# GpSimd's product with C in a selective scan, in halves of two states

## The edit

GpSimd multiplies the two halves of a step separately: `contract(v, 0)` waits for the first scan, `contract(v, 1)` for the second. Work of the experts that is due at slot 2v, which ran ahead of the whole product, now runs between its halves. `hc_done` counts halves, so its other waits count double, and TensorE waits ahead of each half of `add_y` for that half, where it waited once a step.

```diff
@@ -332,7 +332,7 @@
                 b, g = G // GROUPS, G % GROUPS
                 sp.wait_ge(s["c_out"], 16 * (b + 1))
                 if G >= CB:
-                    sp.wait_ge(s["hc_done"], NC * (G - CB + 1))
+                    sp.wait_ge(s["hc_done"], 2 * NC * (G - CB + 1))
                 src = c_dram[b % 2, g * G4:(g + 1) * G4, :].rearrange("(o r) t -> o (r t)", o=1).to_broadcast([128, W])
                 sp.dma_start(cb[:, G % CB, :], src).then_inc(s[f"c_loaded{G % CB}"], 16)
 
@@ -620,8 +620,8 @@
 
             def add_y(v, e):
                 b, (g, c) = v // STEPS, where(v % STEPS)
+                pe.wait_ge(s["hc_done"], 2 * v + e + 1)
                 if e == 0:
-                    pe.wait_ge(s["hc_done"], v + 1)
                     if b == 0 and g == 0 and c == 0:
                         pe.wait_ge(s["bt_ready"], 1)
                         pe.wait_ge(s["uT_copied"], 2)
@@ -1230,7 +1230,7 @@
             def scan(v, e):
                 at = slice(e * 2 * T, (e + 1) * 2 * T)
                 if e == 0 and v >= HS:
-                    dve.wait_ge(s["hc_done"], v - HS + 1)
+                    dve.wait_ge(s["hc_done"], 2 * (v - HS + 1))
                 dve.wait_ge(s["da_ready"], 4 * v + 2 * e + 2)
                 dve.wait_ge(s["x_made"], 2 * v + e + 1)
                 dve.tensor_tensor_scan(hs[:, v % HS, at], da[:, v % DA, at], (pG + pX)[x_bank(2 * v + e)][:, 0:2 * T], 0.0,
@@ -1377,16 +1377,17 @@
                 pool.tensor_scalar(to, at, bt[:, b % 2, j:j + 1], None,
                                    ALU.mult).then_inc(s["dT_pool"], 1)
 
-            def contract(v):
+            def contract(v, e):
                 G = v // NC
-                if v % NC == 0:
+                if v % NC == 0 and e == 0:
                     pool.wait_ge(s[f"c_loaded{G % CB}"], 16 * (G // CB + 1))
-                pool.wait_ge(s["scan_done"], 2 * v + 2)
-                if v >= HC:
+                pool.wait_ge(s["scan_done"], 2 * v + e + 1)
+                if v >= HC and e == 0:
                     pool.wait_ge(s["y_added"], v - HC + 1)
-                pool.tensor_tensor(hc[:, v % HC].rearrange("p e t a -> p e a t"),
-                                   hs[:, v % HS].rearrange("p (e a t) -> p e a t", e=2, a=2),
-                                   cb[:, G % CB].rearrange("p (e a t) -> p e a t", e=2, a=2),
+                half = slice(e * 2 * T, (e + 1) * 2 * T)
+                pool.tensor_tensor(hc[:, v % HC, e].rearrange("p t a -> p a t"),
+                                   hs[:, v % HS, half].rearrange("p (a t) -> p a t", a=2),
+                                   cb[:, G % CB, half].rearrange("p (a t) -> p a t", a=2),
                                    ALU.mult).then_inc(s["hc_done"], 1)
 
             def weighs(mb):
@@ -1449,9 +1450,10 @@
                         scale_u(v // NC + 1)
                     for x in beside:
                         x.upto(2 * st)
+                    contract(v, 0)
                     for x in moe[:b]:
                         x.upto(2 * v)
-                    contract(v)
+                    contract(v, 1)
                     for x in moe[:b]:
                         x.upto(2 * v + 1)
                     for x in beside:
```

## The computation

```python
h = tok(x)                                   # 4 images, 192 tokens, 192 features
# Mamba block, d_inner 384, 64 states:
dA = exp(dt_t[:, :, None] * A)
h  = dA * h + dt_t[:, :, None] * B_t[:, None, :] * x_t[:, :, None]
y_t = einsum('bdn,bn->bd', h, C_t)           # the change is in this product and sum
...
h = layernorm(h + mamba(h))
h = layernorm(h + moe(h))                    # sum over experts of w * ((silu(x wg) * (x wu)) wd)
```

## Baseline

| | |
|---|---|
| median of 3 runs | 675.98 us (674.72 to 676.71) |
| the profiled execution | 677.44 us, its span 675.6 us |
| busy, share of the span | PE 629.8 us (93%), DVE 509.9 (75%), ACT 485.2 (72%), POOL 491.7 (73%) |
| chain that ended last | PE 62%, DVE 14%, ACT 11%, issue 7%, POOL 4% |
| granted TensorE clock, mean | 0.985 |

### Its profile

How to read it: one execution, slowest core, us unless ns; L and a number is a source line. 1 busy time by engine, 2 the same in 40 slices (tenths; PEclk the granted TensorE clock), 3 DMA queues, 4 the chain that set the end, 5 groups by cost and what they waited for, 6 DMA issues and landing times.

```text
span 675.6 us, 13873 instructions
## 1 busy us (share of the span) xinstructions
PE 629.8 (93%) x4728; PEld 574.7 (85%) x4728; DVE 509.9 (75%) x834; ACT 485.2 (72%) x1271; POOL 491.7 (73%) x364
## 2 busy tenths in 40 slices
PE   8879999889799998899989998999989999998996
PEld 7779899788688997799978987899968888997996
DVE  2778887998788979887898979877886777745233
ACT  1577968979999788788889788788797678602110
POOL 0058796789979887789789987698888988932322
PEclk9979999999989999999999999999999999999999
DMA  7401103112134344453344434463245554324772
GB/s 239 155 24 48 48 25 98 47 49 70 48 85 127 116 103 140 118 168 114 118 144 135 138 103 127 133 179 110 90 147 149 168 165 143 106 72 149 223 241 63
DMA packets 36655, 79.83 MB, mean 118 GB/s; under 512 B 5149, under 2 KB 15882, under 8 KB 36586
## 3 DMA queue, kind: packets, MB, share of 16 engines
q1 hardware_dynamic: 35360, 78.58, 38.3%
q10 hardware_dynamic: 1226, 0.37, 0.2%
HBM read 77.95 MB, written 0.98 MB: 117 GB/s over the span
## 4 chain that ended last, share of the span: by engine, by line
PE 62%; DVE 14%; ACT 11%; issue 7%; POOL 4%; DMA 1%; ACTq 0%; DVEq 0%; POOLq 0%
PE pM L701 10%; PE pGG L674 9%; PE pXX L616 8%; PE pYY L632 8%; DVE hs L1236 7%; ACT da L930 6%; PE pGG L682 5%; PE pYY L634 4%; PE pXX L618 3%; ACT dT L943 3%; POOL hc L1387 2%; PE pF L544 2%; DVE pF L1162 2%; DMA convb<-conv_b 1%; PE pXX L610 1%
## 5 line engine op out<-in xcount | busy, mean ns | idle before, releaser
L1387 POOL TENSOR_TENSOR hc<-hs,cb 128x768 f32<-128x768 f32 x192 | 348.2, 1826 | 51.9 <-DVE hs L1236 33.1
L1236 DVE TENSOR_TENSOR_SCAN hs<-da,pXX 128x384 f32<-128x384 f32 x342 | 315.8, 945 | 80.7 <-PE pXX L618 61.2
L930 ACT ACTIVATE da<-dt,aneg 128x191 f32<-128x191 f32 x768 | 278.6, 444 | 1.6 <-DVE dt L1170 1.6
L632 PE MATMUL pYY<-idn,hc 128*128 128x128 f32 x768 | 154.7, 284 | 0.9 <-POOL hc L1387 0.7
L1399 POOL TENSOR_TENSOR hm<-hm,rwb 128x384 f32<-128x384 f32 x64 | 64.0, 1002 | 88.1 <-DVE hm L1248 84.1
L616 PE MATMUL pXX<-idn,dT 128*128 128x128 f32 x576 | 115.6, 283 | 11.8 <-DVE hs L1236 10.9
L632 PEld LDWEIGHTS pYY<-idn,hc 128*128 128x128 f32 x768 | 121.6, 201 | 2.7 <-POOL hc L1387 2.0
L943 ACT ACTIVATE dT<-uT,bt 128x384 f32<-128x384 f32 x192 | 106.6, 605 | 0.0
L634 PE MATMUL pYY<-idn,hc 128*128 128x128 f32 x384 | 105.4, 274 | 0.0
L616 PEld LDWEIGHTS pXX<-idn,dT 128*128 128x128 f32 x576 | 70.7, 142 | 37.3 <-issue 24.8
L701 PE MATMUL pM<-dn_w,hm 128*96 128x192 f32 x512 | 92.6, 327 | 1.4 <-POOL hm L1399 1.4
(11 more groups left out here) (196 smaller groups left out, 724.0 us busy)
## 6 DMA issues: line engine op xcount, KB each, us to landing
gu_w<-wgu SPq DMA_DIRECT2D x64, 384.0 KB, 3.4
cb<-c_dram SPq DMA_DIRECT2D x64, 384.0 KB, 3.7
dn_w<-wd SPq DMA_DIRECT2D x64, 192.0 KB, 2.7
rwb<-rw_dram SPq DMA_DIRECT2D x64, 192.0 KB, 3.8
xb<-x SPq DMA_DIRECT2D x4, 192.0 KB, 4.7
inw<-in_w SPq DMA_DIRECT2D x1, 576.0 KB, 5.0
out<-outb SPq DMA_DIRECT2D x4, 144.0 KB, 2.3
outw<-out_w SPq DMA_DIRECT2D x1, 288.0 KB, 7.5
```

Source lines behind the costliest of these rows:

```text
L632: pe.matmul(y_sum[c][:, 0:128], hc[:, v % HC, e, 0:TA, a], idn[:, 0:128], start=(first and a == 0), stop=(last and a == 1), is_transpose=T ...
L930: act.activation(da[:, v % DA, a * T + 1:(a + 1) * T], dt[:, b % 2, c, 1:T], ACT.Exp, scale=aneg[:, c, n:n + 1]).then_inc(s["da_ready"], 1)
L1236: dve.tensor_tensor_scan(hs[:, v % HS, at], da[:, v % DA, at], (pG + pX)[x_bank(2 * v + e)][:, 0:2 * T], 0.0, ALU.mult, ALU.add).then_inc( ...
L1387: pool.tensor_tensor(hc[:, v % HC].rearrange("p e t a -> p e a t"), hs[:, v % HS].rearrange("p (e a t) -> p e a t", e=2, a=2), cb[:, G % C ...
```

## Measured

The edit cost 0.72% of the run time.

The kernel takes 681.85 us (median of 20 runs, 677.72 to 684.23) where the kernel before takes 676.73 us (20 runs, 672.89 to 679.98). The ratio is 1.0072 (95% interval 1.0054 to 1.0090): slower by 0.7%, about 5 us. The profiled execution took 680.72 us, its span 678.9 us.

A forecast was written before the change was run, and what follows sets the result against it. The prediction took TensorE to bound the kernel where the change acts. About -0.3 us at the last image's end, perhaps -0.5 for other waits and +0.5 for delayed dT scaling gave 675.7 us, range 673.5 to 678.2.

The forecast's parts named there:

- TensorE loses almost nothing to GpSimd's product: Over all 192 steps TensorE's matmuls of y idled 0.9 us, their weight loads 2.7; earlier halves directly give at most about 3.
- two halves cost 178 ns more a step: GpSimd's two half products take about 2004 ns against 1826 whole; about 10 us more from 130 to 300, against 25 idle.
- +0.5 us that the sum has for this scaling: GpSimd's longer step delays its scaling of dT, adding 0.5 us to the time.
- -0.5 us for other waits: Waits other than those at the last image's end shrink by perhaps 0.5 us.
- the end of the last image gains up to 0.3 us: After the last weighing three halves, 3.0 us, replace two whole products, 3.59 us, so y ends up to 0.3 us earlier.
- a first half which runs in GpSimd's idle time is work hidden for free: Ahead of weighing in even slots, GpSimd's idle time hides some 1 us each, paying back much of the added 10 us.
- The strongest way to the slower side: GpSimd's dT scaling and weighing hold TensorE back by a third of the added 10 us in each middle stage, near 682.

## Review

### Why the prediction was wrong

It forecast no change, 675.7 us in a range of 673.5 to 678.2; the kernel took 681.85 us, 0.72% more than before.

- **That TensorE loses almost nothing to GpSimd's product, so little can be won: right.** Its matmuls of y idled 0.9 us before, 0.7 of that for hc, and 0.2 us after.
- **That two halves cost 178 ns more a step, 34 us in all, and that idle time absorbs most of it: nearly right.** A half took 1007 ns, and GpSimd worked 28 us more on the products. Of that, TensorE lost 0.47 us in steps 48 to 56 and 0.13 us in steps 112 to 120, at full clock, where it came to wait 0.7 and 0.6 us for GpSimd's scaling of dT. The +0.5 us that the sum has for this scaling was thus near. Its -0.5 us for other waits does not show: from step 24 on, no stretch compared between the same scans at like granted clock became shorter by more than 0.1 us.
- **That the end of the last image gains up to 0.3 us: right for y.** From the start of the last weighing to the last matmul of y it took 5.57 us before and 5.23 after. The kernel's end does not show it: with early halves, and the negation of the router's maximum given to ScalarE, the last step's first scan to the end took 82.12 us, against 82.13 before, at a granted clock of 0.98 in both.
- **That a first half which runs in GpSimd's idle time is work hidden for free: this step failed.** The prediction counted GpSimd's idle time as room for the added work, and its sum had no term for VectorE. But VectorE used one of GpSimd's pauses. In each image's router, the work that picks the experts of each token, a TENSOR_SCALAR of VectorE negates 96x2 numbers. Where GpSimd multiplies just then, it ended, in both kernels, only with GpSimd's run of products. It stands in the rows as busy time, 1.04 and 1.06 us in the routers that fall into the last two images before the change, so no view of waits shows GpSimd behind it. GpSimd's run was followed by a pause of 1.72 us, not ahead of the weighing but ahead of a product whose second scan was still to come. The early first half filled the start of that pause, and the instruction took 2.43 us in each. The scan behind it came late, TensorE waited 1.06 us for it in place of 0.19 us, and in the last image its granted clock was then 0.91 over the stretch, against 1.00. The six steps around the router took 18.62 and 19.91 us where they had taken 17.53 and 17.52.
- **The strongest way to the slower side, near 682 us, had the time by luck and the wrong main mechanism.** It let GpSimd's scaling of dT and the weighing hold TensorE back by the added work; the scaling cost the 0.6 us above, of some 5. Making only three first halves, those in the router's step of images 1 to 3, wait for their second scan, so that GpSimd pauses earlier in the routers, took nothing of that work away and brought 677.30 us, 1.0019 of before.

The main cause of the 0.7% is thus VectorE's negation of the router's maximum waiting for GpSimd's run of half products. Moved to ScalarE in the first three images' routers, it leaves the changed kernel at 1.0020 (1.0001 to 1.0038), against 1.0072; the same move changes the kernel before by nothing that can be measured (1.0011, 0.9986 to 1.0035). The 0.2% left over, some 1.4 us, is at the edge of the interval; the trace of that kernel has 0.6 us of it in steps 48 to 56 and 112 to 120, at full clock, as after the change.

How the direct loss becomes 5 us is shown in part. In the two traces the routers' stretches account for 1.09 and 2.39 us; the second has the same waits and a lower clock, so some 1.3 us of it is the clock's (an estimate from the first). At the same granted clock the loss is about 3 us: the five runs of each kernel with a clock of 0.982 have medians of 679.13 before and 682.18 after, though they were not taken side by side. Twice 1.09 us in these routers, 0.3 in the router ahead of them (steps 58 to 64, 17.40 and 17.72 us at a clock of 0.80 and 0.81) and 0.6 in steps 48 to 56 and 112 to 120 make as much. The other 2 us go with lower clocks. Over all runs with a clock on record the mean is 0.983 for the changed kernel (20 runs) and 0.989 for the kernel before (29 runs), and in both the runs with the lower clock are on the whole the longer ones. Why the changed kernel has more lost clock is not shown beyond the one router: in the window from 507 to 512 us the trace after has 0.67, but a trace in which only the router's step of images 1 to 3 was multiplied in halves has 0.66 there, at a time ratio of 1.0020.

Also open: with all products in halves, but both halves at the place and after the waits of the whole product, and VectorE negating, the kernel took 679.79 us, and that is no early start. The instruction took 1.49 to 1.66 us there, and giving it to ScalarE brought 675.38 us, 0.9995 of before. With VectorE, though, the two router stretches of the last two images were only 0.14 us longer than before; with either engine steps 48 to 56 were 1.4 us longer; and the mean granted clock was 0.986 with VectorE and 0.991 with ScalarE. So in that arrangement the added work did cost time in one place, and the trace with VectorE does not show where all 4 us went; that time rests on six runs.

### What to carry to other kernels

Before filling an engine's idle time, look for instructions of other engines that end exactly when this engine's run ends: such a wait stands as busy time, and a mean duration that is high for its shape gives it away (658 ns for 96x2 numbers, 0.17 us where GpSimd pauses). If GpSimd's work is to be made denser, try giving such a small instruction, in a serial chain, to ScalarE first: here that took the loss from 0.72 to 0.20%. And an engine's pause can be what lets another one through, even if no semaphore joins the two.

### What the runs showed of the hardware

VectorE's negation of the router's maximum, line 1283, by shape (busy us, mean ns): in the kernel before; in the kernel after; with three first halves of the changed kernel, in the routers' steps, waiting for their second scan; with all halves at the place and after the waits of the whole product; and with whole products but for those three steps in halves:

```profile
L1283 DVE TENSOR_SCALAR nmax<-top 96x2 f32<-96x2 f32 x4 | 2.6, 658 | 0.1
```

```profile
L1283 DVE TENSOR_SCALAR nmax<-top 96x2 f32<-96x2 f32 x4 | 6.0, 1502 | 0.1
```

```profile
L1283 DVE TENSOR_SCALAR nmax<-top 96x2 f32<-96x2 f32 x4 | 4.7, 1178 | 0.1
```

```profile
L1283 DVE TENSOR_SCALAR nmax<-top 96x2 f32<-96x2 f32 x4 | 5.0, 1251 | 0.1
```

```profile
L1283 DVE TENSOR_SCALAR nmax<-top 96x2 f32<-96x2 f32 x4 | 2.7, 677 | 0.1
```

One instruction, the same shape and count, has means of 658 to 1502 ns. It took 0.17 us where GpSimd was pausing, and else ended 0.02 to 0.03 us after a product of GpSimd. The Trainium skill, SBUF — State Buffer, section Who interferes with whom, has VectorE's tensor_scalar among the instructions that can contend with GpSimd for a shared port pair, and says that whoever issues first gets it "for the whole instruction". By that rule the instruction would get through at the end of one half, after about 0.5 us in the last two images (an estimate from the rows after the change: four halves in 3.88 us from 481.15, the instruction from 482.62); the trace after agrees that it blocks fully, but shows it blocked over the boundaries between halves too, 2.43 us. That it is this port pair that holds the instruction back is argued; the runs show only that it ends with GpSimd's products.

Counted in three traces (the kernel after, the one with three waits, the one with all halves at the whole product's place), the waiting instruction met ten boundaries between two half products and got in at none of them, only at the end of the run. In the trace with only three steps in halves it met two boundaries between a whole product and a half and got in at both. What makes the difference was not tried.
